# Causal attention of the first layer rewritten as one continuous pipeline over 64 heads

**Profiler page.** How to read it: one execution, slowest core, us unless ns; L and a number is a source line. 1 busy time by engine, 2 the same in 40 slices (tenths; PEclk the granted TensorE clock), 3 DMA queues, 4 the chain that set the end, 5 groups by cost and what they waited for, 6 DMA issues and landing times. The chain is left out here.

```text
span 2924.1 us, 47062 instructions
## 1 busy us (share of the span) xinstructions
PE 2665.5 (91%) x13634; PEld 2193.8 (75%) x13634; DVE 1784.5 (61%) x2690; ACT 1415.4 (48%) x2942; POOL 777.0 (27%) x666
## 2 busy tenths in 40 slices
PE   6699978898989799977999997999999997899998
PEld 5588857777777488855777775898999994587776
DVE  5444447686868444556555545777777775555554
ACT  2344437676767444433333332666666663333333
POOL 2320012222222420010343333222222222043343
PEclk7799989999999799988999997999999998899999
DMA  6445521010101145525777761333333321577777
GB/s 218 173 154 193 192 91 29 29 36 24 41 23 39 51 161 192 193 84 145 241 240 241 242 189 33 98 101 101 99 96 101 102 87 45 153 243 241 238 241 227
DMA packets 226987, 396.73 MB, mean 136 GB/s; under 512 B 24968, under 2 KB 54152, under 8 KB 225928
## 3 DMA queue, kind: packets, MB, share of 16 engines
q1 hardware_dynamic: 223048, 386.55, 42.5%
q10 hardware_dynamic: 3840, 8.92, 0.8%
HBM read 327.31 MB, written 68.07 MB: 135 GB/s over the span
## 5 line engine op out<-in xcount | busy, mean ns | idle before, releaser
L914 POOL TENSOR_TENSOR acted_f<-acted_f,w_all_f 128x512 f32<-128x512 f32 x222 | 288.2, 1298 | 603.5 <-ACT acted_f L991 588.5
L2396 POOL TENSOR_TENSOR probs_a<-probs_a,inverse_a 128x512 f32<-128x512 f32 x128 | 130.5, 1041 | 445.2 <-DVE inverse_a L2633 445.2
L783 DVE TENSOR_TENSOR prod_f<-acted_f,banks 128x512 f32<-128x512 f32 x128 | 88.0, 687 | 235.3 <-ACT acted_f L748 235.3
L1030 DVE TENSOR_TENSOR h_tail_f<-prod_f,h_tail_f 48x512 fp32r<-48x512 f32 x111 | 143.0, 1288 | 86.4 <-ACT h_tail_f L999 86.4
L997 ACT ACTIVATE h_high_f<-prod_f 128x512 fp32r<-128x512 f32 x111 | 70.2, 633 | 243.7 <-DVE prod_f L1020 233.5
L934 PE MATMUL banks<-xn_high_f,gu_f 128*128 128x512 f32 (+1 forms) x444 | 175.0, 394 | 0.2 <-DMA gu_f<-expert_split 0.2
L935 PE MATMUL banks<-xn_low_f,gu_f 128*128 128x512 f32 (+1 forms) x444 | 175.1, 394 | 0.0
L936 PE MATMUL banks<-xn_high_f,gu_f 128*128 128x512 f32 (+1 forms) x444 | 173.7, 391 | 0.0
L1022 DVE TENSOR_TENSOR prod_f<-acted_f,banks 48x512 f32<-48x512 f32 x111 | 76.8, 692 | 155.7 <-POOL acted_f L914 155.5
L1588 POOL TENSOR_TENSOR wi_low_a<-w_in_a,wi_high_a 128x256 fp32r<-128x256 f32 x66 | 56.8, 862 | 392.5 <-ACT wi_high_a L1829 392.5
L991 ACT ACTIVATE acted_f<-bank 128x512 f32<-128x512 f32 x111 | 66.4, 598 | 187.1 <-PE bank L936 187.1
(11 more groups left out here) (399 smaller groups left out, 8747.2 us busy)
## 6 DMA issues: line engine op xcount, KB each, us to landing
gu_f<-expert_split SPq DMA_DIRECT2D x333, 256.0 KB, 3.1
dn_f<-expert_split SPq DMA_DIRECT2D x222, 256.0 KB, 3.6
expert_split<-ex_split_f SPq DMA_DIRECT2D x104, 512.0 KB, 3.0
w_all_f<-combine_rows SPq DMA_DIRECT2D x111, 256.0 KB, 3.8
ex_raw_f<-in_split_raw SPq DMA_DIRECT2D x104, 256.0 KB, 3.4
wk_a<-expert_split SPq DMA_DIRECT2D x64, 256.0 KB, 2.7
wv_a<-expert_split SPq DMA_DIRECT2D x32, 512.0 KB, 3.8
wq_a<-expert_split SPq DMA_DIRECT2D x64, 256.0 KB, 2.7
```

The costliest lines, as they stand in the source:

```text
L914: nc.gpsimd.tensor_tensor(acted[i][z].unsqueeze(1), acted[i][z].unsqueeze(1), w_all[z, bass.ds(n & 1, 1)], ALU.mult).then_inc(weighted[i], 1)
L1030: nc.vector.tensor_tensor(h_tail[GT], prod[1][UT], h_tail[UT].bitcast(F32), ALU.subtract).then_inc(h_split[1], 1)
L2396: last = nc.gpsimd.tensor_tensor(probs[b][:, :, i], probs[b][:, :, i], inverse[b][:, i].unsqueeze(2).to_broadcast([P, 2, SEQ]), ALU.mult)
```

**Timings so far.**

| | before |
|---|---|
| median of 3 runs | 2931.05 us |
| profiled execution | 2925.89 us, its span 2924.1 us |
| TensorE busy | 2665.5 us (91%) |
| VectorE, ScalarE, GpSimd busy | 1784.5, 1415.4, 777.0 us |
| mean granted clock of TensorE | 0.955 |

**Task.**

```python
def _L0_attn_ref(x, w_q, w_kv, w_dense):
    ...
    q = jnp.einsum('bsh,he->bse', x, w_q).reshape(b, sq, GROUPS, HPG, KVC)
    kv = jnp.einsum('bsh,he->bse', x, w_kv)
    k, v = jnp.split(kv, 2, axis=-1)
    k = k.reshape(b, sk, GROUPS, KVC)
    v = v.reshape(b, sk, GROUPS, KVC)
    scores = jnp.einsum('bqgpd,bkgd->bgqpk', q, k) * (SCALE / LAYER_INDEX)
    scores = scores.astype(jnp.float32) * LAYER_INDEX
    causal = jnp.arange(sq)[:, None] >= jnp.arange(sk)[None, :]
    scores = jnp.where(causal[None, None, :, None, :], scores, -jnp.inf)
    probs = jax.nn.softmax(scores, axis=-1).astype(x.dtype)
    ctx = jnp.einsum('bgqpk,bkgd->bqgpd', probs, v).reshape(b, sq, HEADS * KVC)
    return jnp.einsum('bse,eh->bsh', ctx, w_dense)
...
x = x + _L0_attn_ref(_layernorm(x, axis=-1), L0_attn_w_q, L0_attn_w_kv, L0_attn_w_dense)
```

**Change tried.** The stage becomes a function of its own, unrolled in Python over g = 0 to 63 instead of looped over chunks and pairs of heads, so that the steps run on over the chunk borders. Keys for the next four heads are projected at the end of every fourth step, and one of the next chunk's four value tiles in the step after it; the values stay in their own buffers and are no longer copied for each head. Scores are made two heads ahead and queries three. VectorE takes the reciprocal first in its step, GpSimd multiplies the probabilities by it (VectorE did), and a head's four exponentials stand together at the end of ScalarE's step. The split query weights of all 16 heads stay in SBUF; the output weights are still loaded and split for each head, now through one buffer. `probs` and the small row statistics get three buffers, the transposed probabilities and the context one instead of two. The first chunk's low part moves from GpSimd to VectorE.

```diff
-def attention(nc, k, tag, a, mix):
+def causal_attention(nc, k, tag, a):
...
+        xc_high, xc_low = two("xc_high", [P, KT, CH], F32R), two("xc_low", [P, KT, CH], F32R)
+        wq_raw = two("wq_raw", [P, 4, HID])
+        wq_high, wq_low = one("wq_high", [P, HEADS, HID], F32R), one("wq_low", [P, HEADS, HID], F32R)
+        wo_raw, wo = one("wo_raw", [P, HID]), one("wo", [P, 2, HID], F32R)
...
+        v_high, v_low = two("v_high", [P, 4, GROUPS * D], F32R), two("v_low", [P, 4, GROUPS * D], F32R)
+        q_high, q_low = two("q_high", [P, CH], F32R), two("q_low", [P, CH], F32R)
+        probs = three("probs", [P, 2, WIDE])
+        minus_peak, total, inverse = (three(name, [P, 2, 2]) for name in ("minus_peak", "total", "inverse"))
+        pT_high, pT_low = one("pT_high", [P, 2, WIDE], F32R), one("pT_low", [P, 2, WIDE], F32R)
...
+        def program(prologue, step, epilogue):
+
+            prologue()
+            for g in range(ALL):
+                step(g, g // HEADS, g % 4)
+            epilogue()
+
+        quad_made_in = lambda g: g // 4 + 1
+        tile_made_in = lambda g, c: 4 * (c + 1) + g % HEADS // 4
+        makes_keys = lambda g, b: b == 0 and quad_made_in(g) < QUADS
+        makes_values = lambda c, b: b == 1 and c + 1 < NCH
...
+                def normalise(g):
+                    b = g % 3
+                    pool.wait_ge(inverted, g + 1)
+                    for i in range(2):
+                        rows = probs[b][:, :, AT[i]:AT[i] + SEEN[i]]
+                        last = nc.gpsimd.tensor_tensor(rows, rows, inverse[b][:, i].unsqueeze(2).to_broadcast([P, 2, SEEN[i]]),
+                                                       ALU.mult)
+                    last.then_inc(normed, 1)
+
+                def prologue():
+                    query_weights_low(1)
+                    normalise(0)
+
+                def step(g, c, b):
+                    if g + 1 < ALL:
+                        normalise(g + 1)
+                    if g >= 1:
+                        out_weights_low(g - 1)
+                    if g in (0, 4):
+                        query_weights_low(2 + g // 4)
+
+                program(prologue, step, lambda: out_weights_low(ALL - 1))
...
-                    def step(m, b, first, last):
-                        nxt = (m, 1) if b == 0 else (m + 1, 0)
-                        if last < 2:
-                            scores(c, *nxt)
-                        if mix and b == 0:
-                            values(c, m, 1, proj)
-                        if not mix and last == 0:
-                            queries(c, m + 1, b)
-                        turn_probs(c, m, b)
-                        if not first:
-                            prev = (m, 0) if b == 1 else (m - 1, 1)
-                            project_out(c, *prev, first=isinstance(m, int) and m == 0, final=False)
-                        if mix and last == 0:
-                            queries(c, m + 1, b)
-                        context(c, m, b)
-                        if mix and b == 1 and last == 0:
-                            values(c, m + 1, 0, proj)
-
...
+                def prologue():
+                    keys(0)
+                    values(0, 0)
+                    queries(0)
+                    values(1, 0)
+                    queries(1)
+                    values(2, 0)
+                    scores(0)
+                    queries(2)
+                    values(3, 0)
+                    scores(1)
+
+                def step(g, c, b):
+                    if g + 2 < ALL:
+                        scores(g + 2)
+                    turn_probs(g)
+                    if makes_values(c, b):
+                        values(tile_made_in(g, c), g)
+                    if g + 3 < ALL:
+                        queries(g + 3)
+                    if g >= 1:
+                        project_out(g - 1)
+                    tiles = 4 * NCH if c + 1 == NCH else tile_made_in(g, c) + (1 if b >= 1 else 0)
+                    context(g, c, tiles)
+                    if makes_keys(g, b):
+                        keys(quad_made_in(g))
+
+                program(prologue, step, lambda: project_out(ALL - 1))
...
+                def exponentials(g, i):
+                    b = g % 3
+                    act.wait_ge(peaked, g + 1)
+                    for s in range(2):
+                        row = probs[b][:, s, AT[i]:AT[i] + SEEN[i]]
+                        last = nc.scalar.activation(row, row, ACT.Exp, bias=minus_peak[b][:, i, s:s + 1],
+                                                    accum_out=total[b][:, i, s:s + 1])
+                    if i == 1:
+                        last.then_inc(exped, 1)
...
-                    def step(m, b, first, last):
-                        nxt = (m, 1) if b == 0 else (m + 1, 0)
-                        if not mix:
-                            if last == 0:
-                                take_queries(c, m + 1, b)
-                        elif last == 0:
-                            if b == 0:
-                                take_queries(c, m + 1, b)
-                            else:
-                                in_high_part(c, m + 1, 0)
-                                take_queries(c, m + 1, b)
-                        if mix and b == 0:
-                            take_values(c, m, 1)
-                        take_turned(c, m, b)
-                        if mix:
-                            out_high_part(c, m, b)
-                        if last < 2:
-                            exponentials(c, *nxt)
-                        if not mix:
-                            if last < 2:
-                                in_high_part(c, m + 1 + b, 1 - b)
-                            out_high_part(c, m, b)
-                        if last == 1:
-                            take_chunk((c + 1) & (NCH - 1))
-                        take_context(c, m, b)
-                        if last < 2 and not mix:
-                            take_values(c, *nxt)
-                        if mix and b == 1 and last == 0:
-                            take_values(c, m + 1, 0)
-
...
+                def step(g, c, b):
+                    if g >= 1:
+                        take_context(g - 1)
+                        if makes_keys(g - 1, (g - 1) % 4):
+                            take_keys(quad_made_in(g - 1))
+                        out_weights_high(g - 1)
+                    if g % HEADS == 0 and c + 1 < NCH:
+                        take_chunk(c + 1)
+                    take_turned(g)
+                    if makes_values(c, b):
+                        take_values(tile_made_in(g, c))
+                    if g + 3 < ALL:
+                        take_queries(g + 3)
+                    if g in (0, 4):
+                        query_weights_high(2 + g // 4)
+                    if g + 2 < ALL:
+                        exponentials(g + 2, 0)
+                        exponentials(g + 2, 1)
+
...
-                def normalise(c, m, b):
-                    t = turn(c, m)
-                    dve.wait_ge(exped[b], t + 1)
-                    nc.vector.reciprocal(inverse[b][:], total[b][:]).then_inc(inverted[b], 1)
-                    dve.wait_ge(inverted[b], t + 1)
-                    for i in range(2):
-                        rows = probs[b][:, :, AT[i]:AT[i] + SEEN[i]]
-                        last = nc.vector.tensor_tensor(rows, rows, inverse[b][:, i].unsqueeze(2).to_broadcast([P, 2, SEEN[i]]),
-                                                       ALU.mult)
-                    last.then_inc(normed[b], 1)
...
-                    def step(m, b, first, last):
-                        nxt = (m, 1) if b == 0 else (m + 1, 0)
-                        if last < 2:
-                            mask_scores(c, *nxt)
-                        if not mix:
-                            turned_low(c, m, b)
-                        if last == 0:
-                            (take_queries if mix else queries_low)(c, m + 1, b)
-                        if last < 2:
-                            normalise(c, *nxt)
-                        take_context(c, m, b)
-
...
+                def invert(g):
+                    dve.wait_ge(exped, g + 1)
+                    nc.vector.reciprocal(inverse[g % 3][:], total[g % 3][:]).then_inc(inverted, 1)
...
+                def step(g, c, b):
+                    if g + 1 < ALL:
+                        invert(g + 1)
+                    if g >= 1:
+                        context_low(g - 1)
+                        if makes_keys(g - 1, (g - 1) % 4):
+                            keys_low(quad_made_in(g - 1))
+                    if g % HEADS == 1 and c:
+                        add_chunk(c - 1)
+                    if g + 2 < ALL:
+                        mask_scores(g + 2)
+                        take_peaks(g + 2)
+                    turned_low(g)
+                    if g % HEADS == 0 and c + 1 < NCH:
+                        chunk_low(c + 1)
```

(180 more changed lines are left out.)

571 lines of the change are left out of this document (116 added, 455 removed).

**After the run.** Change in run time: -3.1%.

The changed kernel takes 2842.52 us (median of 4 runs, 2839.73 to 2844.42) against 2931.6 us of the kernel before in the same comparison: ratio 0.9689, 95% interval 0.9669 to 0.9709, so 85 to 97 us less. The forecast was 2863 us with a range of 2848 to 2888 us.

The account below looks back on a forecast made before the run. TensorE was taken to bound the stage: 64 x 6.29 = 403, plus 44 of projections, plus 20 of opening, drain and handoffs, 467 us instead of 535. Saving 68 us gives 2863 us, between 2848 and 2888.

Parts of the forecast that it names:

- a TensorE that no longer waits, in the steps and at the chunk borders: Attention stage: TensorE loses 0.67 us per head waiting, plus stalls in four chunk openings; without them 467 us instead of 535.
- the low part of the transposed probabilities would find enough products to hide behind: In each step, queries between transposes and projection give the low part about 2.8 us of other products instead of 1.4.
- the multiplications come a step ahead of their use: GpSimd's new multiplications of the probabilities come one step before they are used; no size of its own given.
- taking the normalisation from VectorE helps: The change takes the normalisation from VectorE, busy 87.8 of 110 us, to GpSimd, busy 32.8; no separate saving given.
- a denser stream needn't cost clock: TensorE can stay at full clock, as the second attention does while busy 99.87 of 100 us, against 98.9 of 110 here.
- 403 us of steps: The stage's 64 heads at 6.29 us of TensorE work each, if only TensorE bounds.
- 44 of key and value projections: 32 key and value projections strewn over the steps, each six products of 0.23 us, together 44 us.
- 20 of opening, drain and handoffs: Estimated 20 us of the stage's time beside the steps and the key and value projections.
- 6.29 us: TensorE's work per head in steady steps: the 6.96 us period less the 0.67 us wait for the transposed low part.
- the forecast 68: Saving in us claimed for the whole stage, 467 us instead of 535.
- a rival that didn't come: Single output-weight and transposed buffers stall TensorE 2 us a head: 128 us more, kernel 2991 us; slower by over 0.2%: 0.04.

**Why the prediction was right in direction and 20 us short.**

**The main cause is what was forecast: a TensorE that no longer waits, in the steps and at the chunk borders.** From its first product to its last the stage took 534.6 us before and takes 457.5 us now, with the same 2880 matmuls. The windows view of just that stretch (us; busy of TensorE, its weight loads, VectorE, ScalarE, GpSimd; clock; DMA), before and after:

```profile
426.56:961.16 534.60, 477.57 (x2880) 402.79 (x2880) 397.42 (x614) 363.03 (x932) 137.95 (x134) 0.97 0.11 32
```

```profile
421.18:878.66 457.48, 447.29 (x2880) 400.33 (x2880) 306.13 (x491) 286.23 (x808) 155.40 (x195) 0.99 0.08 22
```

TensorE's idle time fell from 57.0 to 10.2 us, which is 46.8 of the 77.1 us; the same products also took 30.3 us less. Each wait at a context costs 0.28 us beside its idle time, in overlap and restart (a step fell by 0.78 us, and the profile lists 0.50 as idle), which for 60 waits is an estimated 17 us; the rest goes with the lower granted clock before, told below, and was not separated further. Two runs of the changed kernel price the two halves. With the pipeline emptied at each chunk border it took 2883.5 us, 41 more (36.2 us in the stage's span). With only the queries put back ahead of the transposes it took 2892.3 us, 50 more (45.5 in the span), and a plain step, one that makes neither keys nor values, went from 6.18 back to the old 6.96 us. The two add up to 82 us of span, more than the 77 gained. They are prices in the changed kernel: 13.3 of the 36.2 us are waits for the single output-weight buffer, which the kernel before, with two, doesn't have at its borders.

**That the low part of the transposed probabilities would find enough products to hide behind: right, but not by the order alone.** In the kernel before, moving only the queries behind the transposes gave 2901.3 us, 28 less, and a step of 6.51 us: TensorE then waited 0.3 us for the normalised probabilities. In the changed kernel, with scores and exponentials one head ahead instead of two, the kernel took 2863.0 us, 20 more, and a step 6.60 us. The prediction took the second head of look-ahead for granted in saying that the multiplications come a step ahead of their use, and gave it no price of its own; it is 20 us.

**That taking the normalisation from VectorE helps: it did almost nothing here.** With VectorE normalising in the changed kernel the steps stayed at 6.18 us, and the kernel took 2848.9 us, 6 more, of which the span shows 3.8, all in the opening; the rest is within what separates two comparisons. In the kernel before, the same move alone made it 32 us slower (2960.9 us), because GpSimd then split the query weights behind its multiplication and the queries waited for them. The changed kernel keeps the split query weights, and its steps show no such wait; that this alone takes the harm away is not shown.

**That a denser stream needn't cost clock: right, and it gave some back.** The rows above show a mean granted clock of 0.97 before and 0.99 after. With its two levels, 2.4 and 1.2 GHz, that is an estimated 30 us of the stage at the lower level before and under 10 us after. At the lower level products of 512 columns start 0.43 us apart and not 0.23, so up to some 10 us of the gain is clock.

**Where the size was off.** The forecast sum was 403 us of steps, 44 of key and value projections and 20 of opening, drain and handoffs: 467 us, and nothing for the way up to the first product. Three terms missed:
- The stage's way up to its first product was left out of the sum, the largest miss. TensorE's idle time ahead of it fell from 16.19 to 8.77 us, 7.4 us. Of these 4.1 us lie between the arrival of the key and value weights and the first product, since the first chunk is now split while the weights are still loading, on VectorE (1.23 us) and not on GpSimd (3.57 us), and the weights in halves. The other 3.3 us lie ahead of that arrival: SyncE no longer works through 47 semaphore operations (2.7 us) and the load of the mask before it starts this load. No run tried either alone. The row with the 16.19 us had been read and used only as a starting point.
- The work of a step was taken as 6.29 us, the old period less its wait. It is 6.18. After a wait the next product starts 0.23 us behind the first of a context, in a stream 0.12 us; so each wait also cost 0.11 us of restart, which the sum counted as work: 64 x 0.11 = 7.0 us (60 of the 64 contexts waited). Before and after:

```profile
776.56 0.39 PE L1515 MATMUL bank<-pT_high_a,vs_a 128*128 128x256 f32 x1 [0.50 <-DVE pT_low_a L1988]
776.79 0.28 PE L1516 MATMUL bank<-pT_low_a,vs_a 128*128 128x256 f32 x1
```

```profile
640.10 0.28 PE L1546 MATMUL bank<-pT_high_a,v_high_a 128*128 128x256 f32 x1
640.22 0.28 PE L1547 MATMUL bank<-pT_low_a,v_high_a 128*128 128x256 f32 x1
```

- The 20 us of the rest were 457.5 - 64 x 6.18 - 32 x 1.39 = 17.5, so 2.5 less. This term is a remainder: it also holds that not every step takes the plain period (52 of the 64 did before, and the last ones of a chunk took 6.0 and 6.4 us).

Together 16.9 us, which with the forecast 68 gives about the 84.5 us (77.1 + 7.4) that the traces show between stage and opening. The two profiled executions differ by 81.8 us, the medians by 89.1: the profiled execution before was 5.7 us faster than its median of 2931.6, the one after 1.6 us slower than its own. Executions of one kernel differ by that much: in the two later comparisons the kernel before ranged from 2922.3 to 2941.7 us, its two slowest (2940.4 and 2941.7) at a mean granted clock of 0.950 and 0.951, the others at 0.954 to 0.958.

**The range was too narrow downwards.** 2848 us left 15 us for all terms being on the safe side, and three of them were, by 16.9 us. Its upper side carried a rival that didn't come: that single buffers for the output weights and the transposed probabilities make TensorE wait in each step. TensorE waits for the output weights 4 times, 4.6 us in all, at the end of the stage, where the steps grow short.

**What to carry to other kernels.**

A wait removed from a stream of matmuls gives back more than its idle time: here a step fell by 0.78 us, of which the profile lists 0.50 as idle, 0.17 is the overlap with the product before and 0.11 the restart. So take the period of a stage that runs without waits, or add the restart, when costing the work of a step. Count the way up to a stage's first product as a term of its own, the issue of its first load included. An offload to an engine that works in order is priced by what then stands behind it, not by its busy share: the same move was worth 4 to 6 us in one kernel and cost 32 in another.

**What the runs showed of the hardware.**

VectorE and GpSimd slow each other in operations with two SBUF operands. The kernel before shows both cases in one trace. VectorE's two multiplications of a head (128x256, then 128x512) take 1.56 us beside GpSimd's splits, and 1.03 us for the first head of a chunk, when GpSimd is idle:

```profile
552.19 1.56 DVE L2019 TENSOR_TENSOR probs_a<-probs_a,inverse_a 128x256 f32<-128x256 f32 x2
552.33 0.87 POOL L1588 TENSOR_TENSOR wi_low_a<-w_in_a,wi_high_a 128x256 fp32r<-128x256 f32 x1 [4.24 <-ACT wi_high_a L1829]
...
574.36 1.03 DVE L2019 TENSOR_TENSOR probs_a<-probs_a,inverse_a 128x256 f32<-128x256 f32 x2
```

In the lists of instruction groups (count | busy us, mean ns), before:

```profile
L1588 POOL TENSOR_TENSOR wo_low_a<-w_out_a,wo_high_a 128x256 fp32r<-128x256 f32 x49 | 56.8, 1160 | 0.0
...
L2019 DVE TENSOR_TENSOR probs_a<-probs_a,inverse_a 128x512 f32<-128x512 f32 x50 | 58.9, 1179 | 0.0
```

With VectorE normalising in the changed kernel, where GpSimd is idle during the multiplication, and its own split runs beside VectorE operations that read one of their operands from PSUM:

```profile
L1512 POOL TENSOR_TENSOR wo_a<-wo_raw_a,wo_a 128x256 fp32r<-128x256 f32 x59 | 43.5, 737 | 353.9 <-ACT wo_a L1685 353.9
...
L1818 DVE TENSOR_TENSOR probs_a<-probs_a,inverse_a 128x512 f32<-128x512 f32 x61 | 41.7, 684 | 0.0
```

The same multiplication of 128x512 falls from 1179 to 684 ns and the same split of 128x256 from 1160 to 737 ns. The Trainium skill, GPSIMD Engine Reference, section Specifications, names it: GpSimd's way to SBUF is shared with VectorE, with contention when a VectorE instruction has two SBUF inputs. These rows agree. It also suggests why the order alone, in the kernel before, stopped at 6.51 us: VectorE's normalisation took 1.57 us there and 1.03 us where GpSimd was idle, a difference larger than the 0.33 us that were missing. No run tried that alone.

GpSimd's own multiplication of 128x512 took 1042 ns in the changed kernel, 1.5 times VectorE's 684:

```profile
L1524 POOL TENSOR_TENSOR probs_a<-probs_a,inverse_a 128x512 f32<-128x512 f32 x63 | 65.6, 1042 | 0.0
```

The Trainium skill, GPSIMD Engine Reference, section Engine selection, gives about twice for two-input operations; here the measured ratio is smaller.

Emptying the stream at a border also cost TensorE its full clock for a moment: with the borders drained, behind an idle time of 1.79 us, products of 512 columns started 0.43 us apart at the border and 0.23 us apart in the steps.
